# Summing the gathered rows of a head: one long product and one long sum, or 16 fused multiply-adds

### What is the reference?

```python
kv_scores, indices = _pk(x, Wq_pk, pk_keys)          # 16 weights and 16 rows for each position and head
offsets = jnp.arange(HEADS, dtype=indices.dtype) * NUM_KV
ind = indices + offsets[None, None, :, None]
k = jnp.einsum('bnhk,bnhkd->bnhd', kv_scores, keys_table[ind])
v = jnp.einsum('bnhk,bnhkd->bnhd', kv_scores, values_table[ind])
sim = jnp.einsum('bihd,bjhd->bhij', q, k)
...
out = jnp.einsum('bhij,bjhd->bhid', jax.nn.softmax(sim, axis=-1), v)
```

### Which lines change?

`sum_rows` no longer writes products into `got`. It keeps two running sums, one for even picks in `kv` and one for odd picks in the new tile `odd`. The first pick of each is a product, the other 14 picks are fused multiply-adds with the weight as a scalar for each partition, and a last addition joins both sums. Each running sum has a semaphore of its own, on which its next operation waits. The order of the work around it and the transfers are as they were.

```diff
+        odd = m.sb("odd", [Q, 2 * C])
...
-            def sum_rows(b, t, h, link):
-
+            def sum_rows(b, t, h):
+
+                base = ((b * NQ + t) * HEADS + h) * (TOP // 2)
                 dve.wait_ge(got_in[h % SLOTS], ((b * NQ + t) * (HEADS // SLOTS) + h // SLOTS + 1) * 16 * TOP)
-                g = got[:, h % SLOTS, :, :]
-                link(dve.tensor_tensor(g, g, share[:, t, h, :].unsqueeze(2).to_broadcast([Q, TOP, 2 * C]), ALU.mult))
-                dve.tensor_reduce(ap(kv, 0, Q, (t * 2 * HEADS + h) * C, [[HEADS * C, 2], [1, C]]),
-                                  g.rearrange("p k (a c) -> p a c k", a=2), AX_X, ALU.add).then_inc(s["sums_done"], 1)
+                both = [[HEADS * C, 2], [1, C]]
+                even_sum = ap(kv, 0, Q, (t * 2 * HEADS + h) * C, both)
+                odd_sum = odd[:].rearrange("p (a c) -> p a c", a=2)
+                for k in range(TOP):
+                    row = got[:, h % SLOTS, k, :].rearrange("p (a c) -> p a c", a=2)
+                    total_, done = (odd_sum, s["odd_sums"]) if k % 2 else (even_sum, s["even_sums"])
+                    weight = share[:, t, h, k:k + 1]
+                    if k == 1:
+                        dve.wait_ge(s["sums_done"], (b * NQ + t) * HEADS + h + SLOTS)
+                    if k < 2:
+                        dve.tensor_scalar(total_, row, weight, None, ALU.mult).then_inc(done, 1)
+                    else:
+                        dve.wait_ge(done, base + k // 2)
+                        dve.scalar_tensor_tensor(out=total_, in0=row, scalar=weight, in1=total_,
+                                                 op0=ALU.mult, op1=ALU.add).then_inc(done, 1)
+                dve.wait_ge(s["even_sums"], base + TOP // 2)
+                dve.wait_ge(s["odd_sums"], base + TOP // 2)
+                dve.tensor_tensor(even_sum, even_sum, odd_sum, ALU.add).then_inc(s["sums_done"], 1)
```

More of the change, by code:

```diff
@@ L1342, in memory_attention @@
                  "x_done x_read fin_diff fin_exp rows_ready sums_done kat_ready s_done neg_done exp_done turned_done "
-                 "slots_taken result_ready turned_copied pv_done o_ready ot_done ot_ready chain_c chain_b").split()
+                 "slots_taken result_ready turned_copied pv_done o_ready ot_done ot_ready odd_sums even_sums chain_c chain_b").split()
         s = {n: m.sem(n) for n in names}
@@ L1641, in _ @@
             select(0, 0, lead, 0)
-            CHAIN = NORM_CHAIN + 2 + NQ * 27
+            CHAIN = NORM_CHAIN + 2 + NQ * 19
             def batch(b, is_last):
@@ L1651, in batch @@
                         if t < NQ:
-                            sum_rows(b, t, h, link)
+                            sum_rows(b, t, h)
                         if h == SELECT_AFTER and (t + 1 < NQ or t + 1 == NQ and not is_last):
```

### Where does the old version spend its time?

The page is one execution under the profiler, slowest core; times in us unless marked ns, Lnnn a source line. Parts: engine busy times, 40 slices in busy tenths (PEclk is TensorE's granted clock), DMA queues, the critical chain, the costliest instruction groups (busy, mean ns, idle before and its releaser), DMA issues. The chain is left out here.

```text
span 22538.0 us, 368907 instructions
## 1 busy us (share of the span) xinstructions
PE 14834.0 (66%) x130417; PEld 7100.4 (32%) x130417; DVE 14098.6 (63%) x30345; ACT 10613.0 (47%) x13992; POOL 6833.0 (30%) x6158
## 2 busy tenths in 40 slices
PE   5999999999999999999977882222222222232313
PEld 3333333333333333333344551122111212121212
DVE  4776767767677776767745555555555555555554
ACT  2887878878787887878832441000000000000000
POOL 0000000000000000000000005777777777777776
PEclk6999999999999999999967885555555555555555
DMA  0000000000000000000000001111111111111111
GB/s 28 2 2 2 2 2 2 2 2 2 2 2 2 2 2 2 2 2 2 2 2 3 1 1 34 47 46 47 47 46 47 47 46 47 46 47 46 47 46 41
DMA packets 224104, 450.03 MB, mean 20 GB/s; under 512 B 116794, under 2 KB 117506, under 8 KB 221876
## 3 DMA queue, kind: packets, MB, share of 16 engines
q0 software_dynamic: 196608, 403.05, 6.8%
q1 hardware_dynamic: 25372, 19.88, 0.3%
HBM read 419.49 MB, written 1.52 MB: 19 GB/s over the span
## 5 line engine op out<-in xcount | busy, mean ns | idle before, releaser
L694 ACT ACTIVATE l_diff_a<-l_keys,l_qcol 128x742 f32 (+1 forms) x10752 | 8812.9, 904 | 842.3 <-PE l_p_dist L406 776.8
L578 DVE TENSOR_SCALAR l_diff_v<-l_keys,l_qcol 128x742 f32 (+1 forms) x12992 | 7129.2, 603 | 2566.8 <-PE l_p_dist L406 2506.2
L406 PE MATMUL l_p_dist<-l_diff_a,l_sel 128*32 128x371 f32 x43008 | 8547.6, 479 | 256.1 <-ACT l_diff_a L694 128.9
L406 PE MATMUL l_p_dist<-l_diff_v,l_sel 128*32 128x371 f32 x51968 | 8052.1, 479 | 0.0
L1375 POOL DMA_INDIRECT mem_got<-in_L_ffn_table_dram,mem_rows x6144 | 6817.9, 1110 | 1998.1 <-issue 1948.5
L406 PEld LDWEIGHTS l_p_dist<-l_diff_a,l_sel 128*32 128x32 f32 x43008 | 2550.7, 109 | 4264.5 <-issue 2969.3
L817 POOL IOTA moe_ids_int<- 106x56 int32 x1 | 0.2, 192 | 11451.3 <-POOLq L291 11451.3
L1423 PE MATMUL mem_p_t<-ident,mem_probs 128*128 128x128 f32 x1344 | 370.8, 421 | 3958.9 <-ACT mem_probs L1705 3956.8
L1597 DVE TENSOR_TENSOR mem_got<-mem_got,mem_share 128x2048 f32<-128x2048 f32 x384 | 881.4, 2295 | 3073.7 <-DMA mem_got<-in_L_ffn_table_dram,mem_rows 3058.5
L406 PEld LDWEIGHTS l_p_dist<-l_diff_v,l_sel 128*32 128x32 f32 x51968 | 2417.5, 110 | 29.6 <-issue 29.6
L1705 ACT ACTIVATE mem_probs<-mem_p_s,mem_top 128x128 f32<-128x128 f32 (+5 forms) x384 | 243.5, 634 | 4422.9 <-DVE mem_top L1607 4422.9
(11 more groups left out here) (379 smaller groups left out, 13834.0 us busy)
## 6 DMA issues: line engine op xcount, KB each, us to landing
mem_got<-in_L_ffn_table_dram,mem_rows POOLq DMA_INDIRECT x6144, 2.5
tok_windows<-in_x_dram SPq DMA_DIRECT2D x8, 1669.5 KB
tok_frames<-in_x_dram SPq DMA_DIRECT2D x8, 187.5 KB
out_dram<-H SPq DMA_DIRECT2D x1, 1484.0 KB
den_before<-den_xn SPq DMA_DIRECT2D x1, 1470.0 KB
moe_w<-in_L_ffn_W_dram SPq DMA_DIRECT2D x2, 256.0 KB
l_wqv_in<-in_L_attn_wqv_w_dram SPq DMA_DIRECT2D x1, 384.0 KB
mem_keys_in<-in_L_ffn_pk_keys_dram SPq DMA_DIRECT2D x1, 128.0 KB, 2.6
```

Source lines behind the costliest of these rows:

```text
L406: last = pe.matmul(p_dist[32 * g:32 * g + 32, base + half * BANK:base + half * BANK + HALF], weights, tile[:, half * HALF:(half + 1) * HAL ...
L578: dve.tensor_scalar(diff_v[:, n % V_RING, :], keys[:, h, :], qcol[:, h, pair:pair + 1], 0.0, ALU.subtract, ALU.max).then_inc(s["tiles_v"], 1)
L694: act.activation(diff_a[:, n % A_RING, :], keys[:, h, :], ACT.Abs, bias=qcol[:, h, pair:pair + 1], scale=-1.0).then_inc(s["tiles_a"], 1)
```

### How fast was the old version?

| what | value |
|---|---|
| time of three runs, median (lowest to highest) | 22560.69 us (22541.44 to 22570.69) |
| span of the profiled execution (its only recorded time) | 22538.0 us |
| busy: PE, DVE, ACT, POOL | 14834.0, 14098.6, 10613.0, 6833.0 us |
| the chain of work that ended last, by engine | POOL 29%, issue 8%, PE 2%, DVE 1% |
| long sum of a head, DVE L1598, x384 | 1377.6 us busy, 3587 ns each |
| long product of a head, DVE L1597, idle before it | 3073.7 us, nearly all for the gathered rows |
| gathered by GpSimd's queue | 403.05 MB in 196608 packets |

### Faster or slower?

The kernel needs nearly the same time, 0.28% less.

The changed kernel takes 22490.99 us (median of nine runs, 22477.43 to 22505.83), the kernel before 22557.33 us beside it. The ratio is 0.9972, with a 95% interval of 0.9962 to 0.9982: faster by 0.28%, some 66 us, where 320 us were forecast. The profiled execution has a span of 22483.9 us, 54.1 us less than before.

A forecast was written before the change was run, and what follows sets the result against it. The prediction took GpSimd's issuing of gathers as the bound. Removing 450 us of holds by the product and adding 130 us by fused operations saves 320 us, giving 22240 us, between 22100 and 22420.

The forecast's parts named there:

- GpSimd sets the end, and VectorE's time does not: Memory stage: GpSimd issuing gathers, 6817.9 us busy and 1998.1 us of pauses, is the bound; a shorter VectorE sum gains almost nothing.
- operations which read two tiles hold the issues, and the long sum does not: Gather issues: a 0.94 us issue took 1.91 us, held by the long two-tile product, not by the sum after it.
- 450 us of holds belong to the removed product: Sum of a head: of about 1040 us of holds, some 450 us, 1.2 us a head, come from its long product.
- a run of fused operations would hold an issue for 0.1 us, 0.35 us a head, 130 us in all: New sum of a head: three or four issues meet each run, each waiting at most the rest of one short operation.
- one issue that took 0.94 us among fourteen short two-tile additions: Issue at 18176.52 in the profile before: taken as showing that an issue should get in between short two-tile operations.
- The slower outcome that was named: Dense fused operations hold an issue for the whole run, at least 3.3 us: 390 us more, 22950 us; slower had chance 0.12.

### Why was the prediction wrong?

Main cause: the fused operations follow each other without a pause, each starting 0.08 us before the one ahead ends, and an issue of GpSimd that asks late in such a run (in the sixth of 14 operations or later) and within 0.04 us after the start of one of them is held, as a rule to the end of the run: 335 of 369 such issues for 0.3 us or more. The holds by the sum of a head were 448.7 us before and 445.7 us after. A pause after every operation brought them to 42.2 us. One pause of 0.03 us in the middle of each run, with nothing else in the code changed, brought them to 45.1 us and the kernel to 22117.77 us, beside 22576.9 us for the kernel before; as the pause also shifts the moment at which later issues ask, it is not shown how much of this is due to that shift.

- **That GpSimd sets the end, and VectorE's time does not: right.** VectorE's sum of a head got 1.35 us shorter, 384 times (518 us), and the kernel gained only 66 us; with one running sum, in which each operation waits for the one before, the sum took 6.16 us in place of 4.55 and the kernel was 346 us faster (22144.93 against 22490.99).
- **That operations which read two tiles hold the issues, and the long sum does not: right.** With one-tile operations in place of the fused ones, denser still, no issue was held by them and the kernel took 22073.07 us. The Trainium skill, "SBUF — State Buffer", section "SBUF: two separate sides", says that VectorE with two SBUF inputs takes a pair of ports shared with GpSimd, for the whole instruction, against a GpSimd operation that reads SBUF. The trace agrees for single long operations: an issue was let go when the 2.29 us product ended, and when the 6.82 us products did. In a run of short ones 338 issues were held for 1.2 us on average by operations of 0.35 us, so there the end of one instruction isn't what decides.
- **That 450 us of holds belong to the removed product: right,** 448.7 us by the trace.
- **That a run of fused operations would hold an issue for 0.1 us, 0.35 us a head, 130 us in all: wrong, and the step that failed.** It measured 1.16 us a head, 445.7 us. The ground for it was one issue that took 0.94 us among fourteen short two-tile additions. That issue asked less than 1 us after these began, and 0.11 us after the start of one of them; in the changed kernel too only one of 386 issues is held for 0.3 us or more in the first five operations, and of all that ask at another moment than the first 0.04 us of an operation, 3 of 464. A run of 14 is longer: of the issues that asked in its last six operations 72% were held for 0.3 us or more. With a pause after every operation, or with one in the middle, the forecast size would even have been too high (0.11 and 0.12 us a head).
- **The slower outcome that was named, an issue gets no gap and waits for the whole run, at 22950 us: half of it happened.** The early issues do get in, so the held ones wait for the rest of the run, 1.2 us on average, and not for all of it. The total came out beside the old one by chance.
- **What did make the kernel 66 us faster was not the holds by the sum:** the unchanged first long product of the selection held the issues for 264.1 us in place of 303.7, and GpSimd waited 22.9 us for a slot in place of 49.5. That the shorter sum brought about either is not shown.

### What carries over to other kernels?

Where GpSimd's issues set the end, count VectorE's operations that read two tiles of SBUF, and look at where an issue gets in, not at how long VectorE is busy. Splitting one long operation into many short ones helped here only once the short ones left a pause: one dependent chain in place of two was worth 343 us and an extra wait after six of 14 was worth 393 us, each taken from its gain on the kernel before beside it (409.7 and 459.1 us, where the change alone gained 66.3). One issue in the trace that got through shows that it can get through at that place and moment, not that it does all along a run of another length.

### What was not expected of the hardware?

- A pause of 0.03 us in a run of 4.69 us decides over 400 us of holds (445.7 against 45.1).
- In the unbroken run 0.04 us decide whether an issue that asks in the sixth of 14 operations or later is held: 335 of 369 that asked within 0.04 us after the start of an operation were held for 0.3 us or more, and 2 of 112 that asked at another moment. With operations of 112 columns the moment was 0.08 to 0.14 us after a start (310 of 322 long holds).
- Fused operations of 128 columns with the weight as a scalar for each partition took 0.344 us and started every 0.263 us; with 112 columns 0.329 and 0.246 us; the products of 128 columns took 0.290 us.
- Dependent fused operations start 0.035 us after the end of the one before, so one chain in place of two costs a run 1.6 us (6.16 against 4.55) and costs the kernel little, GpSimd's wait for slots of 68.7 us in place of 22.9.
- Running sums in PSUM, which would leave a fused operation only one tile of SBUF to read, were not tried: the stage's own tiles in PSUM already take eight banks.
